# Attention step with the out-projection tiles placed between the query projection tiles

**Profile.** How to read it: one execution, slowest core, us unless ns; L and a number is a source line. 1 busy time by engine, 2 the same in 40 slices (tenths; PEclk the granted TensorE clock), 3 DMA queues, 4 the chain that set the end, 5 groups by cost and what they waited for, 6 DMA issues and landing times.

```text
span 1004.7 us, 13147 instructions
## 1 busy us (share of the span) xinstructions
PE 925.4 (92%) x4192; PEld 759.5 (76%) x4192; DVE 655.5 (65%) x924; ACT 413.9 (41%) x714; POOL 471.3 (47%) x337
## 2 busy tenths in 40 slices
PE   4677999999999799999999999999999999898987
PEld 3555788888888587877877878778787787776866
DVE  7999733211111767758868577696775886869686
ACT  3112254422322563444645435455354464534531
POOL 3666422222222746546455464464654645535451
PEclk9989999999999899999999999999999999989999
DMA  5433415100100512202313022131220221443324
GB/s 182 136 94 104 188 64 211 55 20 1 42 0 1 209 63 85 84 0 83 106 64 146 0 83 80 46 125 63 83 83 0 83 99 68 147 126 103 107 52 136
DMA packets 21631, 85.96 MB, mean 86 GB/s; under 512 B 2656, under 2 KB 3808, under 8 KB 17760
## 3 DMA queue, kind: packets, MB, share of 16 engines
q1 hardware_dynamic: 21600, 85.56, 24.8%
HBM read 68.78 MB, written 16.78 MB: 85 GB/s over the span
## 4 chain that ended last, share of the span: by engine, by line
issue 35%; PE 26%; POOL 22%; DVE 13%; ACT 2%; DMA 2%; POOLq 1%; SPq 0%; DVEq 0%; ACTq 0%
PE bank L960 25%; POOL d_r L923 13%; POOL rot L932 8%; DVE gu_w L613 4%; DVE magic L602 2%; DVE d_sb L735 1%; DVE acc L792 1%; DVE fz L621 1%; DVE q_r L716 1%; DMA stage<-mlp_gate 1%; DVE rot L710 1%; ACT q_r L443 1%; DVE d_sb L781 1%; DMA x_sb<-in_x_nat 1%; ACT d_r L490 1%
## 5 line engine op out<-in xcount | busy, mean ns | idle before, releaser
L960 PE MATMUL bank<-xn,aw 128*128 128x512 f32 x1152 | 271.5, 391 | 0.8 <-DVE aw L627 0.8
L923 POOL TENSOR_TENSOR d_r<-d_sb,d_r 128x512 fp32r<-128x512 f32 x160 | 219.6, 1386 | 111.9 <-ACT d_r L490 109.6
L960 PEld LDWEIGHTS bank<-xn,aw 128*128 128x128 f32 x1152 | 214.8, 188 | 46.4 <-issue 2.1
L932 POOL TENSOR_TENSOR rot<-rot 128x512 f32<-128x512 f32 x80 | 129.9, 1623 | 194.8 <-DVE rot L710 194.8
L960 PE MATMUL bank<-xn,gu_w 128*128 128x512 f32 (+1 forms) x768 | 190.0, 400 | 15.5 <-DVE gu_w L613 14.0
L960 PEld LDWEIGHTS bank<-xn,gu_w 128*128 128x128 f32 x768 | 146.8, 193 | 53.1 <-DVE gu_w L613 19.9
L960 PE MATMUL bank<-o_r,ow 128*128 128x512 f32 (+1 forms) x816 | 184.1, 380 | 0.0
L960 PEld LDWEIGHTS bank<-o_r,ow 128*128 128x128 f32 x816 | 147.3, 191 | 27.4
L490 ACT CAST d_r<-d_sb 128x512 fp32r<-128x512 f32 x160 | 97.1, 619 | 166.6 <-DVE d_sb L781 137.6
L895 POOL TENSOR_TENSOR fsplit<-fz,fsplit 128x512 fp32r<-128x512 f32 x48 | 62.8, 1307 | 152.1 <-ACT fsplit L388 151.9
L621 DVE SCALAR_TENSOR_TENSOR fz<-bank,scale_sb,fz 128x512 f32<-128x512 f32 x48 | 35.9, 748 | 142.1 <-PE bank L960 141.4
(11 more groups left out here) (65 smaller groups left out, 920.0 us busy)
## 6 DMA issues: line engine op xcount, KB each, us to landing
xn<-xn_split SPq DMA_DIRECT2D x15, 2048.0 KB, 7.9
stage<-in_mlp_w SPq DMA_DIRECT2D x36, 256.0 KB, 2.6
xn_split<-xn SPq DMA_DIRECT2D x4, 2048.0 KB, 8.7
stage<-in_attn_w SPq DMA_DIRECT2D x4, 1536.0 KB, 6.3
mlp_gate<-gout SPq DMA_DIRECT2D x16, 256.0 KB, 2.8
stage<-in_out_w SPq DMA_DIRECT2D x4, 1024.0 KB, 4.9
stage<-in_x_t SPq DMA_DIRECT2D x15, 256.0 KB, 4.9
stage<-mlp_gate SPq DMA_DIRECT2D x15, 256.0 KB, 5.5
```

Of the source, the lines that this page charges most:

```text
L923: pool.tensor_tensor(d_r[:, e % SRING, 1, :], d_sb[:, e % SRING, :], d_r[:, e % SRING, 0, :].bitcast(F32), ALU.subtract).then_inc(d_lo, 1)
L932: pool.tensor_tensor(rot1[:, r % RRING, :], rot1[:, r % RRING, :], rot2[:, r % RRING, :], ALU.add).then_inc(qk_sum, 1)
L960: last = pe.matmul(dst, a, b, start=start and x == 0, stop=stop and x == len(pairs) - 1)
```

**Starting point.**

| | before |
|---|---|
| time, median of 3 runs | 1006.91 us (1005.05 to 1008.02) |
| span of the profiled execution | 1004.7 us |
| PE busy | 925.4 us, 92% |
| VectorE (DVE) busy | 655.5 us, 65% |
| ScalarE (ACT) busy | 413.9 us, 41% |
| GpSimd (POOL) busy | 471.3 us, 47% |
| chain that ended last | issue 35%, PE 26%, POOL 22%, DVE 13% |
| mean granted TensorE clock | 0.978 of full speed |

**Computes.**

```python
q, k, v = (jnp.einsum('bsd,ed->bse', x, w) ... for w in (wq, wk, wv))   # 16 heads of 128
q = _rope(q)
k = _rope(k)
...
def step(kv, inp):
    qi, ki, vi = inp
    scores = jnp.einsum('bhid,bhjd->bhij', qi, ki) * diag[None]
    o_intra = jnp.einsum('bhij,bhje->bhie', scores, vi)
    o_inter = jnp.einsum('bhid,bhde->bhie', qi * q_dec[None, :, :, None], kv)
    kv = blk[None, :, None, None] * kv + jnp.einsum('bhjd,bhje->bhde', ki * k_dec[None, :, :, None], vi)
    return (kv, o_intra + o_inter)
...
return jnp.einsum('bse,de->bsd', o, wo)

xn = _layernorm(x, axis=-1)
s = attention(xn)
g = _silu(ffn(xn))          # gate, up and down with float8-rounded weights
x = x + s * g
```

**Modification.** Three of the four out-projection tiles of step n move in front of the end of the projections of n+1: tile 0 stands after the query tile q1, tile 1 after q2, tile 2 after q3. Tile 3 stands behind the state and ahead of scores 0 to 2. VectorE accumulates tiles 0 to 2 inside its projection rounds, and tile 3 after the decay of blocks 0 to 2. The score blocks change order: the two that need only two heads each come first, and the wait of scores 0 asks for the heads of its block alone. Out-projection tile 2 uses bank 1 in place of bank 4, and the waits for banks are changed to suit. The arithmetic is the same.

```diff
@@ -45,13 +24,13 @@
 HALF = S // 2
 
 
-BLOCKS = [(3, 0, HG, 3, 1), (2, 0, 2, 2, 2), (2, 2, 2, 2, 2), (0, 0, HG, 1, 1), (1, 0, HG, 1, 1), (0, 0, HG, 0, 1)]
+BLOCKS = [(2, 0, 2, 2, 2), (2, 2, 2, 2, 2), (3, 0, HG, 3, 1), (0, 0, HG, 1, 1), (1, 0, HG, 1, 1), (0, 0, HG, 0, 1)]
 NBL = len(BLOCKS)
 
 OTILES = [(slice(0, 2), slice(HALF, S)), (slice(2, 4), slice(HALF, S)),
           (slice(0, HG), slice(P, 2 * P)), (slice(0, HG), slice(0, P))]
-ODONE = [1, 2, 4, 5]
-OF_BLOCK = [None, 0, 1, 2, 2, 3]
+ODONE = [2, 2, 4, 5]
+OF_BLOCK = [0, 1, None, 2, 2, 3]
 NOT = len(OTILES)
 LAG = 3
 
@@ -157,7 +136,7 @@
         inter_ps = o_ps[0:2]
 
         proj_ps = [bank[4], bank[5], bank[0], bank[1], bank[2], bank[4]]
-        out_ps = [bank[5], bank[0], bank[4], bank[5]]
+        out_ps = [bank[5], bank[0], bank[1], bank[5]]
         st_ps = bank[3]
 
         tail_ps = [[bank[5], bank[0], bank[4], bank[1]], [bank[2], bank[6], bank[7], bank[5]]]
@@ -745,7 +724,7 @@
                 dve.tensor_tensor(st_r[:, 1, :, :], st_ps[:].rearrange("p (h e) -> p h e", h=HG),
                                   st_r[:, 0, :, :].bitcast(F32), ALU.subtract).then_inc(st_lo, 1)
 
-            def projections(n, g, tables=None, beside={}):
+            def projections(n, g, tables=None, beside={}, after={}):
 
 
 
@@ -765,6 +744,8 @@
                         dve.wait_ge(decay_in, tables * 32 + 32)
                     if r >= 2:
                         q_decay_head(n, r - 2)
+                    for other in after.get(r, ()):
+                        other()
                 qk_rest(n, QK - 1)
                 q_decay_head(n, HG - 1)
 
@@ -824,6 +805,11 @@
                 dve.tensor_tensor(x, gate, x, ALU.add).then_inc(tail_d, 1)
 
             def step(n, g, b, start=False, edge=False, final=False, last=False):
+                def collect(u):
+                    accumulate(n, b, u)
+                    if final and u < KT - 1:
+                        finish(n, b, u)
+
                 for t in range(HEAD, NBL):
                     decay_block(n, t)
                     if edge and t == HEAD:
@@ -847,20 +833,16 @@
                         beside = {r: [lambda t=t: aw_split_lo(g + 1, t) for t in ts] for r, ts in ((0, (3, 4)), (1, (5,)))}
                     if start:
                         beside = {r: [lambda h=h: ow_split_lo(g, h) for h in hs] for r, hs in ((0, (0, 1, 2)), (1, (3,)))}
-                    projections(n + 1, g + 1 if edge else g, g + 1 if edge else None, beside)
+                    after = {r: [lambda u=r - 2: collect(u)] for r in (2, 3, 4)}
+                    projections(n + 1, g + 1 if edge else g, g + 1 if edge else None, beside, after)
                 if last:
                     for k in range(len(TAIL)):
                         tail_piece(k)
                     return
-                for u in range(KT):
-                    if u == 2:
-                        st_rest(n + 1)
-                    if u == KT - 1:
-                        for t in range(HEAD):
-                            decay_block(n + 1, t)
-                    accumulate(n, b, u)
-                    if final and u < KT - 1:
-                        finish(n, b, u)
+                st_rest(n + 1)
+                for t in range(HEAD):
+                    decay_block(n + 1, t)
+                collect(KT - 1)
 
             rotate(0, 0)
             projections(0, 0, 0)
@@ -1033,8 +1015,10 @@
                 if tile == 0 and not first:
                     pe.wait_ge(xn_in, n * 16)
 
-                if tile < 2 and not first:
-                    pe.wait_ge(acc_d, (n - 1) * KT + 3 + tile)
+                if tile == 0 and not first:
+                    pe.wait_ge(rot_d, n * QK)
+                elif tile == 1 and not first:
+                    pe.wait_ge(acc_d, (n - 1) * KT + KT)
                 elif 2 <= tile < PT - 1 and not first:
                     pe.wait_ge(decayed, n * NDEC)
                 elif tile == PT - 1 and not first:
@@ -1082,20 +1066,23 @@
                                                         for a, c in SPLIT], start=(h == 0), stop=False)
                     last.then_inc(d_used, 1)
 
-            def projections(n, g_edge=None, skip_first=1):
+            def projections(n, g_edge=None, skip_first=1, beside={}):
                 for tile in range(skip_first, PT):
                     project(n, tile, g_edge)
                     if tile == 2:
                         transpose_v(n)
                         transpose_k(n)
+                    for other in beside.get(tile, ()):
+                        other()
 
             def scores(n, t):
                 j, h0, nh, i0, ni = BLOCKS[t]
                 if t >= TRING:
                     pe.wait_ge(decayed, n * NDEC + VD + t - TRING + 1)
-                elif t == 0:
-                    pe.wait_ge(qk_lo, n * QK + QK)
-                    if_later(n, lambda: pe.wait_ge(acc_d, n * KT + 2))
+                else:
+                    pe.wait_ge(qk_lo, n * QK + 1 + h0 + nh)
+                    if t < 2:
+                        if_later(n, lambda: pe.wait_ge(acc_d, n * KT + 2 + t))
                 products(sc_ps[t % TRING][:], [(k_r[:, a, bass.ts(j, P)], q_r[:, c, h0:h0 + nh, i0 * P:(i0 + ni) * P])
                                                for a, c in SPLIT]).then_inc(score_d, 1)
 
@@ -1108,10 +1095,10 @@
                 if t == NBL - 1:
                     pe.wait_ge(o_lo, n * NOT + 1)
                 pe.wait_ge(d_lo, n * NEL + e + 1)
-                if t == 0:
+                if OF_BLOCK[t] is None:
                     for x in range(2):
                         tile = o_ps[x][:].rearrange("p (h c) -> p h c", h=2)[:, :, P:HALF]
-                        last = products(tile, pairs(slice(x * HALF, (x + 1) * HALF)), start=False, stop=False)
+                        last = products(tile, pairs(slice(x * HALF, (x + 1) * HALF)), start=False, stop=True)
                     last.then_inc(d_used, 1)
                 else:
                     x = OF_BLOCK[t]
@@ -1135,7 +1122,7 @@
                 elif u == 1:
                     pe.wait_ge(rot_d, n * QK + QK + 2)
                 elif u == 2:
-                    pe.wait_ge(rot_d, n * QK + 2 * QK)
+                    pe.wait_ge(rot_d, n * QK + QK + 3)
                 else:
                     pe.wait_ge(acc_d, n * KT + KT + 1)
                 products(out_ps[u][:], [(ow[:, a, h, bass.ts(u, P)], o_r[:, c, h, :])
@@ -1154,18 +1141,20 @@
                 if last:
                     last_out_projection(n)
                     return
-                projections(n + 1, g_edge)
-                pe.wait_ge(o_lo, n * NOT + NOT)
-                if start:
-                    pe.wait_ge(ow_lo, g * HG + HG)
-                for u in range(KT):
-                    if u == 2:
-                        state(n + 1)
-                    if u == KT - 1:
-                        for t in range(HEAD):
-                            scores(n + 1, t)
-                        inter(n + 1)
-                    out_projection(n, g, u)
+
+                def first_out():
+                    pe.wait_ge(o_lo, n * NOT + NOT)
+                    if start:
+                        pe.wait_ge(ow_lo, g * HG + HG)
+                    out_projection(n, g, 0)
+
+                projections(n + 1, g_edge, beside={3: [first_out], 4: [lambda: out_projection(n, g, 1)],
+                                                   5: [lambda: out_projection(n, g, 2)]})
+                state(n + 1)
+                out_projection(n, g, KT - 1)
+                for t in range(HEAD):
+                    scores(n + 1, t)
+                inter(n + 1)
 
 
             pe.wait_ge(f_d, NB * MT - 1)
```

**Predicted.** TensorE was taken to pace the attention stage, pausing only where scores 0 wait for VectorE. From 1006.9 us, 35 us go (29 of waits, 5.5 of slower matmuls) and 7 us come back: 979 us, range 971 to 990.

**After the run.** Change in run time: -1.5%.

The changed kernel takes 990.53 us (989.87 to 991.13, 4 runs) against 1006.06 us (1005.05 to 1008.02, 4 runs): a ratio of 0.9845 (0.9829 to 0.9860). It is 15.5 us or 1.55% faster, clear of the spread but under 2%.

A forecast was written before the change was run, and what follows sets the result against it.

The forecast's parts named there:

- What bounds the kernel: Attention stage: TensorE sets the pace without a pause, except 15 waits of the next step's scores 0 for VectorE, 29.3 us.
- The ordinary steps: Twelve waits of scores 0 for VectorE, about 1.45 us each, were expected to go.
- GpSimd's rests: Before the first product with v: rests no longer covered by out-projection tile 4, new wait 0.5 us a step, 7 us over 15.
- q3's chain: Copy, sum, rounding and rest of query tile q3: about 5.5 us, covered by about 7 us of TensorE work behind q3.
- The reason given for them: The 15 waits: q1, q2, q3 leave TensorE back to back, vector engines fall behind, the accumulation freeing scores' bank comes last.
- The last group: Last group's three steps: longer waits go, plus 1.84 us of slower score matmuls each, 5.5 us; new wait somewhat above 0.5 us.
- the slow clock: Last group, after the 3.94 us pause: nine score matmuls took 4.18 us instead of 2.34; 5.5 us in three steps to go.
- The strongest way to the other side: Products with v wait over 2.3 us every step for an uncovered chain, clock falls: about 1012 us; slower had chance 0.04.

**Why the prediction had the direction right and the size wrong.**

The prediction was faster, 979 us within 971 to 990; measured were 990.53 us, so 15.5 us of gain where 28 were forecast. Counted by a mark of 2%, 1.55% is "the same", an outcome that had been given 0.03.

**What bounds the kernel: right.** TensorE paced the attention stage, and its pauses ahead of the first scores of a step, 29.3 us in 15 waits, were what could be won. All 15 are gone as waits for an accumulation. That it worked without a pause elsewhere was nearly so: four more waits came to 2.7 us.

**The ordinary steps: about right in size.** The forecast took 1.45 us from each of twelve steps and gave 0.5 us back for GpSimd's rests, which the fourth out-projection tile no longer covers: 11.4 us net. Measured was an ordinary step of 39.60 us in place of 40.70, so 1.10 us of net gain and 0.35 us given back. TensorE's weight loads now wait 0.51 us ahead of the first product with v, where the forecast had it, and 0.43 us ahead of the inter-chunk product, where it had none; both are in part overlapped by matmuls. Three of the steps, those in which one group of heads follows another, gained 1.65 us, which the forecast didn't have. In all 13.5 of the 16.3 us between the profiled executions were gained ahead of the last group.

**q3's chain: covered, with less to spare than forecast.** The forecast put copy, sum, rounding and rest at 5.5 us against about 7 us of work on TensorE behind q3. The row it took the sum from was the key tile's. q3 took 6.3 us (579.52 to 585.84 us), and the scores began 0.28 us later, without a wait.

**The reason given for them: only in part.** The prediction named two reasons: the query tiles leave TensorE back to back, so that the vector engines fall behind, and the accumulation that frees the scores' bank comes last. The second is enough for the ordinary steps. With TensorE's order left as it was, and the two accumulations merely put ahead of q3's rest in VectorE's queue, an ordinary step took 39.63 us. In the kernel before, both tiles had been ready since about 586.3 us (two tiles in 5.60 us from 580.73), and were accumulated from 590.53 us on. So the main cause of the measured gain is that accumulations no longer stand last in VectorE's queue: over the eleven steps between the scores at 387.83 us and those at 837.20 us in the kernel before, this order alone took 11.7 us off, and the whole change 13.8 us. Whether TensorE's new order would have gained without it was not run. The Trainium skill's PSUM — Partial Sum Buffer, in "Engine vs sequencer instructions", calls VectorE's queue strictly first in, first out; the traces agree, as an accumulation that had been ready for 4 us waited behind an operation that wasn't.

**The last group: the step that failed.** The forecast took the waits of 3.95 us and the slow clock after them away as if they were the ordinary waits grown longer, three steps of 3.95 + 1.84 us, less a new wait of somewhat over 0.5 us: 15 us or more. Measured were 2.8 us. What these waits had above 1.45 us had another origin, the finish of an output tile on VectorE: its two operations, a product into `stage` and a sum into `fin`. Before the change the finish of tile 0 stood ahead of the accumulation of tile 1, which the scores awaited (877.28 to 879.64 us):

```profile
876.57 0.68 DVE L792 TENSOR_TENSOR acc<-bank,acc 128x512 f32<-128x512 f32 x1
...
877.28 0.69 DVE L799 TENSOR_TENSOR stage<-acc,stage 128x512 f32<-128x512 f32 x1
...
878.01 1.63 DVE L806 TENSOR_TENSOR fin<-stage 128x512 f32<-128x512 f32 x1
879.57 0.68 DVE L792 TENSOR_TENSOR acc<-bank,acc 128x512 f32<-128x512 f32 x1
```

The change puts the finish of tile 2 ahead of q3's rest, where it is just as much in the way: waits of 4.20, 4.19 and 1.98 us, 10.4 us in place of 11.9 us. The prediction saw two added operations in each round and priced them, with all else that would come back, at 7 us over fifteen steps, although 0.5 us in each of fifteen is 7.5 us already; it never followed what they wait for. Its 1.84 us for the slow clock was the first step's; the other two had 1.57 and 1.52 us (nine score matmuls in 3.91 and 3.86 us instead of 2.34).

Two runs take this apart. With the store of output tile 0 issued ahead of the 2 MB load, the two long waits fell to 1.71 and 1.98 us and the kernel to 986.31 us: 2.49 and 2.21 us of them were a store behind a load, and the slow clock came with it. With the finish moved behind the decay of blocks 0 to 2, the waits for q3's rest fell to 0.38, 0.55 and 0.55 us and the kernel to 983.33 us. So moving the finish away from q3's rest gave back 7.2 of the 11.5 us by which the measured time exceeded the forecast. With the finish moved, 7.5 us of shorter waits remained, in part because it now holds back the decay of a later block. How the rest of the 11.5 us divides is open. Whether some order of the last group reaches 979 us was not tried.

**The strongest way to the other side** did not happen: the first product with v waited about half a microsecond in an ordinary step, not over 2.3 us.

The new order of the score blocks carries nothing that could be told from the spread: with the old order the changed kernel took 991.88 us, and its ordinary step 39.55 us.

**What to carry to other kernels.**

When a wait ends on an operation of a vector engine, look at when its input was ready: if that was microseconds earlier, moving it ahead in that engine's queue may give most of what a reordering of TensorE would (here 11.7 of 13.8 us). Before an operation is placed ahead of a critical one in an in-order queue, follow everything it waits for as well, down to the stores and to what those queue behind. Steps that look alike but wait nearly three times as long may have another cause; price them from their own rows.

**What the runs showed of the hardware.**

- A 256 KB store issued 0.37 us after a 2 MB load landed 9.8 us after its issue at the longest, where the shortest of the same steps took 2.4 us. With the store of tile 0 ahead of the load the median over the same steps was 2.6 us. The Trainium skill's DMA: Bandwidth & Descriptors, in "Queues, rings and completion order", says that each DMA engine takes the descriptors of a ring in their order; these times agree.
- q3's rest, VectorE reading two SBUF operands, took 1.30 us when GpSimd had begun a piece before it (at 588.25 us, the rest at 588.97 us) and 0.68 us when GpSimd was done. The accumulation, which reads one operand from PSUM, took 0.68 us beside such a GpSimd piece (begun at 583.81 us, the accumulation at 584.06 us in the changed kernel). By the Trainium skill's SBUF — State Buffer, "Who interferes with whom", a VectorE instruction with two SBUF inputs contends with a GpSimd one that reads SBUF; the traces agree.
- Pauses of TensorE of 1.98 us left its clock at full speed in two places and were followed by a slower one in a third (six matmuls in 2.54 us instead of 1.65), and so was one of 2.65 us in the run with the former block order (a granted clock of 0.60 over 4 us). The pauses of 3.9 us and more between the steps were all followed by a slow stretch: in the kernel before, the granted clock was 0.50 of full speed, the lower of its two levels (1.2 GHz of 2.4), over the 4.3 us behind the first of them (the figure after the busy times):

```profile
880.30:884.60 4.30, 4.21 (x11) 3.37 (x12) 4.11 (x7) 0.00 (x0) 0.00 (x0) 0.50 0.83 131
```
